# Normalising x in two column halves, with longer runs of filling products ahead of its transposes and projections

## What was changed

`norm1` now makes each row's `xn` with two VectorE instructions of 128 columns in place of one of 256, and each raises the semaphore `s_norm` by one; a transpose of PE waits for the half that it reads. The counts of the filling products in PE's list go from 3, 4, 3 and 3 to 12, 9, 3 and 8: 12 once x has landed, 9 once the second variance is made, 3 once the second power is made (as before), 8 between the transposes and q1. Nothing else changes.

```diff
@@ def program_steps():
     pe = [
-        ('keep', 3, 'x'), ('keep', 4, 'stats1'), ('keep', 3, 'rstd1'), ('xTa',), ('xTv',), ('keep', 3, ''), ('q1', 1), ('k1', 1), ('mT',), ('k1', 0),
+        ('keep', 12, 'x'), ('keep', 9, 'stats1'), ('keep', 3, 'rstd1'), ('xTa',), ('xTv',), ('keep', 8, ''), ('q1', 1), ('k1', 1), ('mT',), ('k1', 0),
@@
-        signalled(s_norm, dve_od.of("norm1", "norm_s", "norm2"))
+        signalled(s_norm, [n for t in dve_od.of("norm1", "norm_s", "norm2") for n in ([(t, k) for k in range(KT)] if t[0] == "norm1" else [t])])
@@ GpSimd, resid1
-                    pool.wait_ge(s_norm, upto(s_norm, dve_od.last("norm1")))
+                    pool.wait_ge(s_norm, upto(s_norm, (dve_od.last("norm1"), KT - 1)))
@@ VectorE
                 elif kind == "norm1":
-                    normalise(s, ("stats1", s[1]), lambda j: tb[:, s[1], :], lambda j: xn[:, s[1], :])
+                    for k in range(KT):
+                        cols = slice(k * P, (k + 1) * P)
+                        normalise(s, ("stats1", s[1]), lambda j: tb[:, s[1], cols], lambda j: xn[:, s[1], cols])
@@ TensorE, xTa and xTv
                     for n, k in todo:
                         b = n[1]
                         i = nc.tensor.transpose(banks[k][:, b * T:(b + 1) * T], xn[:, b, k * P:(k + 1) * P], ident[0:T, 0:T])
-                        pe.held(i, s_norm, upto(s_norm, n))
+                        pe.held(i, s_norm, upto(s_norm, (n, k)))
```

## The program it belongs to

```python
def _layernorm(x, g, b, eps=1e-05):
    mu = jnp.mean(x, axis=-1, keepdims=True)
    var = jnp.var(x, axis=-1, keepdims=True)
    return (x - mu) * jax.lax.rsqrt(var + eps) * g + b

x = _layernorm(tgt, ln1_g, ln1_b)                 # tgt: 16 x 112 x 256
q, k, v = split(x @ sa_wqkv)                      # 16 heads of 16
wei = softmax(mask(q @ k.T * C ** -0.5))
result = tgt + merge(wei @ v) @ sa_wproj + sa_bproj
xq = _layernorm(result, ln2_g, ln2_b)
xs = _layernorm(src, ln2_g, ln2_b)                # src: 16 x 375 x 256
result = result + cross_attention(xq @ ed_wq, xs @ ed_wkv) @ ed_wproj + ed_bproj
h = relu(_layernorm(tgt, ln3_g, ln3_b) @ ff_w1 + ff_b1)
result = result + (h @ ff_w2 + ff_b2)
```

## Where the time went without the edit

| | before |
|---|---|
| time, median of 3 runs | 79.9 us (79.88 to 79.95) |
| time of the profiled execution | 80.08 us |
| its span, slowest of 8 cores (core 0) | 78.5 us |
| spans of the cores | 76.2 to 78.5 us |
| PE busy in the span | 72.8 us (93%) |
| DVE busy | 49.7 us (63%) |
| ACT busy | 41.5 us (53%) |
| POOL busy | 10.4 us (13%) |
| PE's share of the chain that ended last | 78% |

### Its profile

The page is one execution under the profiler, slowest core; times in us unless marked ns, Lnnn a source line. Parts: engine busy times, 40 slices in busy tenths (PEclk is TensorE's granted clock), DMA queues, the critical chain, the costliest instruction groups (busy, mean ns, idle before and its releaser), DMA issues.

```text
span 78.5 us, 2050 instructions; the slowest of 8 cores (76.2 to 78.5 us)
## 1 busy us (share of the span) xinstructions
PE 72.8 (93%) x828; PEld 52.0 (66%) x828; DVE 49.7 (63%) x125; ACT 41.5 (53%) x67; POOL 10.4 (13%) x23
## 2 busy tenths in 40 slices
PE   2979999999998999999999999999999999999960
PEld 1327797777866767577775766776967776685720
DVE  3383885896993275457999994356998904423640
ACT  1500429377799991381708729455338668447100
POOL 4932004003060000600000002000000700000000
PEclk9999999999999999999999999999999999999999
DMA  0869999999940000000000000000000000020002
GB/s 0 223 167 265 309 269 303 325 295 209 295 178 0 0 0 8 0 0 0 0 8 0 4 0 0 0 0 8 0 0 8 0 0 0 0 59 8 8 0 58
DMA packets 3389, 5.91 MB, mean 75 GB/s; under 512 B 410, under 2 KB 970, under 8 KB 3380
## 3 DMA queue, kind: packets, MB, share of 16 engines
q1 hardware_dynamic: 3252, 5.66, 25.2%
q10 hardware_dynamic: 128, 0.11, 0.5%
HBM read 5.55 MB, written 0.23 MB: 74 GB/s over the span
## 4 chain that ended last, share of the span: by engine, by line
PE 78%; ACT 8%; DMA 4%; DVE 4%; issue 1%; POOL 1%; ACTq 0%
PE misc L664 34%; PE xb L789 8%; PE pvb L840 7%; PE xb L809 6%; PE misc L861 5%; PE misc L872 5%; ACT xb L448 4%; DMA tb<-x 4%; PE xb L762 3%; PE xb L802 2%; PE misc L840 2%; ACT xsT L453 1%; DVE negm L585 1%; PE misc L716 1%; DVE stats L502 1%
## 5 line engine op out<-in xcount | busy, mean ns | idle before, releaser
L490 ACT ACTIVATE prob<-xb 125x896 f32<-125x896 f32 (+1 forms) x16 | 13.8, 916 | 7.3 <-PE xb L809 6.9
L481 ACT ACTIVATE mcopy<-xb 112x1000 f32<-112x1000 f32 x6 | 6.0, 1004 | 7.4 <-PE xb L789 7.4
L404 POOL TENSOR_TENSOR rstd<-veps,mhalf 112x1 f32<-112x1 f32 (+1 forms) x6 | 4.0, 674 | 35.2 <-DVE veps L510 35.2
L623 DVE STREAM_TRANSPOSE ot<-pvb 128x512 f32<-128x512 f32 (+1 forms) x4 | 2.6, 651 | 8.2 <-PE pvb L840 5.7
L664 PE MATMUL misc<-xT,wf_sb 128*128 128x224 f32 x32 | 7.3, 362 | 0.1
L789 PE MATMUL xb<-k2t,q2z 32*112 32x250 f32 (+1 forms) x128 | 6.7, 334 | 0.2
L664 PE MATMUL misc<-wv_sb,xsT 128*125 128x256 f32 x24 | 6.6, 397 | 0.0
L664 PEld LDWEIGHTS misc<-xT,wf_sb 128*128 128x128 f32 x32 | 5.8, 190 | 0.8 <-issue 0.6
L840 PE MATMUL pvb<-prob,v 125*17 125x112 f32 (+1 forms) x208 | 6.3, 261 | 0.0
L789 PEld LDWEIGHTS xb<-k2t,q2z 32*112 32x112 f32 x128 | 4.6, 171 | 2.3 <-ACT mcopy L481 0.9
L664 PE MATMUL misc<-xsT,wk_sb 128*128 128x375 f32 x16 | 5.9, 492 | 0.0
(11 more groups left out here) (102 smaller groups left out, 124.9 us busy)
## 6 DMA issues: line engine op xcount, KB each, us to landing
wf_sb<-wf SPq DMA_DIRECT2D x8, 256.0 KB, 9.7
xs<-src SPq DMA_DIRECT2D x2, 336.0 KB
wk_sb<-wk SPq DMA_DIRECT2D x2, 256.0 KB, 7.0
wv_sb<-wv SPq DMA_DIRECT2D x2, 256.0 KB, 8.8
wq1v_sb<-wq1v SPq DMA_DIRECT2D x1, 266.5 KB, 3.7
wps_sb<-wps SPq DMA_DIRECT2D x1, 256.0 KB, 8.6
wpe_sb<-wpe SPq DMA_DIRECT2D x1, 256.0 KB, 10.2
wq_sb<-wq SPq DMA_DIRECT2D x1, 256.0 KB, 10.6
```

Source lines behind the costliest of these rows:

```text
L404: i = G.tensor_tensor(rstd[0:rows, w, b, 0:n], veps[0:rows, w, b, 0:n], mhalf[0:rows, 0:n], ALU.pow)
L481: act.held(A(mcopy[:, slot, :, :], xb[0:T, 2:4, 0:4 * SC], ACT.Copy), s_xf, upto(s_xf, (("max2", *s[1:]), 1))).then_inc(s_mc, 1)
L490: i = A(prob[0:n, slot_of(s, jp), :, :], xb[0:n, 2 * jp:2 * jp + 2, 0:MP * T], ACT.Exp, scale=SCALE)
```

## Expected

The slowest core bounds the time, its PE at the lower clock through transposes and projections. 79.9 - 1.4 (lag regained) + 0.2 (queued products) - 0.1 (halves) gave about 78.6 us, range 77.9 to 79.6.

## Timing with the edit

Run time went down by 1.5%.

| | before | after |
|---|---|---|
| time, median of 4 runs each | 79.93 us (79.88 to 80.15) | 78.91 us (78.64 to 79.24) |
| ratio to before, 95% interval | | 0.9851 (0.9821 to 0.988) |
| time of the profiled execution | 80.08 us | 78.99 us |
| span of its slowest core | 78.5 us | 77.5 us |
| spans of its eight cores | 76.2 to 78.5 us | 76.3 to 77.5 us |

A forecast was written before the change was run, and what follows sets the result against it.

The forecast's parts named there:

- the late core's clock was behind, though its granted clock read 1.00: Transposes of xn: core 0's PE evidently ran at 1.2 GHz some microseconds longer; four transposes took 0.95 against 0.60 us.
- the clock had merely not risen yet: Before the transposes: core 0 and others like it would, with the added products, reach the upper level as core 3 does.
- the idle time of 0.51 us ahead of the transposes: Core 0's PE stood idle between filling products while its clock was low; the added products close that 0.51 us.
- more products ahead of the transposes cure it: Added filling products bring the upper clock level before the transposes; chance of a faster kernel 0.82.
- The gain of 1.4 us: Start of first scores: core 0's lag of 1.60 us behind core 3, less 0.17 there before the transposes.
- The queue of filling products: Ahead of the transposes: products not yet at full speed hold them back 0.1 to 0.3 us; at full speed, nothing.
- the sum: Forecast time of the kernel: 79.9 - 1.4 + 0.2 - 0.1, about 78.6 us.
- The halves, at most 0.1 us: Normalising x in halves frees the third transpose perhaps 0.1 us sooner, worth 0.1 us at most.

## Looking back

### Why the prediction was right, and where it missed

The forecast was 78.6 us within 77.9 to 79.6 us; measured were 78.91 us, down from 79.93 us. The main cause is the one it named: before, the slowest core did its transposes and first projections at TensorE's lower clock, and the filling products end that. With the products alone, x normalised in one instruction per row as before, the kernel took 78.68 to 79.24 us, the same as with the full change, and none of 38 cores was late (span over 77.7 us), against 19 of 182 before the change.

- **That the late core's clock was behind, though its granted clock read 1.00.** Shown for the profiled execution. The same four transposes took 0.95 us on the late core and 0.60 us on another, the first four projection products 1.86 and 1.02 us. With no filling products 23 of 32 cores were late and the time was 80.67 to 81.08 us. The Trainium skill agrees (TensorE: Matmul & The Clock Gate, Part 1): by it the array starts at the lower of two clocks and activity releases the upper one, observed in a rhythm that doesn't start anew with the kernel. That the late core is another one in each execution is in accord with the latter, but no run here could set that rhythm.
- **That the clock had merely not risen yet.** This is half of it. Nine of the 19 late cores of before show a mean granted clock of 0.978, a recorded fall, and ten show 1.000. With no filling products a trace shows a core with that 0.978: it ran its transposes in 0.67 us, so its clock had risen, and then it fell to the lower level for most of 3.8 us in its projections. So some late cores of before most likely rose and fell again, which the prediction did not think of. The added products removed both kinds: none of the 70 cores run with them, with or without the halves, was late.
- **That the idle time of 0.51 us ahead of the transposes tells the late core from the fast one.** Not so as read. Core 3, the fast one it was compared with, stood idle for 0.44 us in the same place and its clock rose all the same; cores 1, 5 and 6 stood idle for 0.45 to 0.56 us there, but their clocks had risen during the opening products and stayed up. What differs is when the clock rises, and that is chance as far as the runs show.
- **That more products ahead of the transposes cure it.** Right, shown by changing only that. Two more opening products, with the old number of filling products, left 1 of 78 cores late. Raising the first count alone, from 3 to 12, left 0 of 32; raising only the last, from 3 to 8, left 7 of 38. Of the products added, the first nine very likely do the work. Whether they act by closing an idle time or by adding work is not told apart by these runs.
- **The gain of 1.4 us, taken from the lag between two cores.** Right in size. Executions of before with a late core took 79.90 us in the mean (12 of them), those without 78.53 us (10), which is 1.4 us less. What kept the measured gain at 1.0 us is what the change added to the other cores, below.
- **The queue of filling products, put at 0.1 to 0.3 us on a late core, and nothing on others.** This term of the sum was too small and in the wrong place. Its premise was that the other cores are at full speed during the products; some are and some are not, so the first 24 take from 1.56 to 2.70 us where they run as one group. Behind such a queue the transposes came up to 0.58 us later than xn allowed, and 0.65 us with the products alone. The mean span of the cores that aren't late rose from 76.5 to 76.9 us, to 76.8 us with the products alone, and to 76.7 us when only the first count was raised to 12. So the sum had 0.1 us of price in all, and about 0.4 us were paid.
- **The halves, at most 0.1 us.** They give nothing that reaches the scores. Counted from the first statistics of x, on core 0 after against core 3 before, the last half of xn ends 0.11 us later (2.88 against 2.77 us). ScalarE's share of the transposed x starts 0.12 us sooner (3.06 against 3.18 us), but VectorE's starts 0.03 us later (3.30 against 3.27 us). With the halves alone scores started at 12.44 against 12.46 us, with x landed at the same time.
- **What the sum didn't have.** The slowest core after waited for data: on core 4 the statistics of the context stood ahead of a copy of q1 and began only at 10.72 us, when the context had landed; the scores came 0.66 us later than the chain of x alone would have had them. The same wait exists before on cores that weren't the slowest (10.15 us on core 1). That the context landed later after the change is not shown to come of the change. The landing of x differs too: on core 2 after its first statistics start at 4.61 us, against 3.64 to 4.34 us on the cores before, and its span was 77.2 us although its transposes were not held up by the queue.

There is luck in the measured gain. All four timed executions of before took 79.88 us or more, as they do with a late core. Among the executions timed beside the experiments, on other occasions, 11 of 21 had one, and at that share four out of four come about once in 13 times. The mean of the 21 is 79.24 us, against 78.93 us for the four of the change and 79.02 us for the four with the products alone. From these means the change is worth about 0.2 to 0.3 us over many executions. That is an estimate across chips, and a loose one: on the chip where both ran, the products alone took 79.02 us in the mean of four and before 79.09 us in the mean of seven that scatter from 78.28 to 80.16 us, which shows no gain in the mean. What the change does reliably is to remove the executions near 80 us; against an execution of before without a late core the products cost 0.9%.

### What to carry to other kernels

Compare the same instruction's duration between cores before believing a granted clock of 1.00: a core whose products take 1.6 to 1.8 times as long as its neighbour's is at the lower clock, and in a kernel timed by its slowest core that one core is the time. Keep PE at work until the clock has risen, but with no more products than that needs, since real work queues behind them: two more opening products, issued before x lands, did nearly as much for the clock as 19 more filling products issued after it (1 late core in 78 against none in 70), and cost the other cores 0.1 us where those cost 0.3 to 0.4 us. A difference that depends on chance per core and execution is measured by counting cores over all executions, not by a median of four.

### What the runs showed of the hardware

- The granted clock in the trace didn't show the state before the first rise: it read 1.00 on core 0 before, where projections ran at the lower rate to about 10 us. It did show a later fall, as 0.54 and 0.56 in two stretches with no filling products, and as a mean of 0.978 over that core's span. The Trainium skill warns that such clock events can be unreliable on this chip (TensorE: Matmul & The Clock Gate, "Seeing it yourself"); the durations decide here.
- The clock rose at different moments on the eight cores of one execution of the same program: during the opening products, before 5 us, on three cores of the kernel before, and at about 10 us on two.
- A clock once risen outlived an idle time of 0.60 us. With no filling products 1.40 us with 0.05 us of work was followed by a fall to the lower level, seen from 8.2 us on, and idle times of 1.30 to 1.74 us on four more cores were followed by one as well; on core 5 of that profile an idle time of 1.17 us was not, and it ended at 76.5 us.
